# Mean and variance of an edge stage's source rows: ScalarE passes with accumulators in place of VectorE's statistics

### What does this kernel compute?

```python
h = relu(layernorm(x))                       # x: 100000 x 256, float32
q, k, v = h @ Wq + bq, h @ Wk + bk, h @ Wv + bv        # 4 heads of 64
score = einsum('ehd,ehd->eh', q[src], k[dst]) / 8      # 25000 edges, sorted by dst
a = exp(score - segment_max(score, dst)[dst])
agg = segment_sum(v[src] * (a / segment_sum(a, dst)[dst]), dst)
skip = h @ Wskip + bskip
gate = sigmoid(concat([skip, agg, skip - agg]) @ Wg + bg)
r = layernorm(gate * skip + (1 - gate) * agg) * ln_scale + ln_bias
out = x + where(r > 0, r, alpha * r)
```

### Which lines change?

The mean and variance of the source rows are no longer made by VectorE's statistics (four, and four aggregates, in a step). ScalarE makes them in eight passes over 128 x 256 values: four with Identity, whose accumulator is the sum scaled by F^-1.5 (the mean over 16), and four with Square, whose scale and bias subtract the mean and whose accumulator is the variance. VectorE makes the bias of the source rows in an operation of its own, with the factor 16. Groups 0 and 1, whose statistics are taken during the dense stage, stay with VectorE, and so do the destination rows.

```diff
         meta = sb("meta", [P, GF, META])
         rows_idx = sb("rows_idx", [P, GF, 3 * R], i32)
         meta_b = sb("meta_b", [P, 2, META])
+        stat_scr = [setup_scr[:, :], g13_bc[:, :], g23_bc[:, :], wd_sb[:, 0, 0:F]]
         idx_b = sb("idx_b", [P, EU, 3 * R], i32)
         xsrc = sb("xsrc", [P, XR, R * F])
         estats = sb("estats", [P, 2, 2 * R, 6])
...
         split_step = sem("split_step")
         e_stats_ready = sem("e_stats_ready")
         e_mv_ready = sem("e_mv_ready")
+        e_mean_ready = sem("e_mean_ready")
+        e_var_ready = sem("e_var_ready")
         e_mmv_ready = sem("e_mmv_ready")
         e_log_ready = sem("e_log_ready")
         e_seed_ready = sem("e_seed_ready")
...
                 b = j % 2
                 dve.wait_ge(e_stats_ready, g + 1)
                 nc.vector.memset(wait_mark[:, 0:1], 0.0)
-                for r in range(R, R + 1) if e_fix(g, 0) else range(2 * R):
+                for r in range(R, R + 1) if e_fix(g, 0) else range(0 if isinstance(g, int) and g < 2 else R, 2 * R):
                     last = nc.vector.bn_aggr(emom[:, b, r, :], estats[:, b, r, :])
                 last.then_inc(e_mv_ready, 1)
...
                 b = j % 2
                 lo, hi = root_columns(i)
                 dve.wait_ge(e_rstd_ready, i + 3)
+                if lo == 0 and e_past(i, 0):
+                    dve.wait_ge(e_var_ready, R * (i + 1 if not e_fix(i, 2) else G - 2))
+                    nc.vector.scalar_tensor_tensor(out=ebias[:, b, 0:R], in0=emom[:, b, 0:R, 0], scalar=-F ** 0.5, in1=erstd[:, b, 0:R],
+                                                   op0=ALU.mult, op1=ALU.mult)
+                    lo = R
                 nc.vector.scalar_tensor_tensor(out=ebias[:, b, lo:hi], in0=emom[:, b, lo:hi, 0], scalar=-1.0, in1=erstd[:, b, lo:hi],
                                                op0=ALU.mult, op1=ALU.mult).then_inc(e_xbias_ready, 1)
...
                 for n in range(4):
                     if mixed:
                         edge_coefficients(i - 2, j - 2, n)
-                    if loaded_next and not e_fix(i, 2):
-                        edge_stat(i + 2, j + 2, n)
                 if mixed:
                     edge_mix(i - 2, j - 2)
                 if scored:
...
+            def source_mean(g, j, r):
+
+                if r == 0:
+                    act.wait_ge(src_loaded[j % XR], 16 * R * (e_turns(g, j, XR, 0) + 1))
+                    act.wait_ge(e_xbias_ready, g - 1)
+                nc.scalar.activation(stat_scr[r], xsrc[:, j % XR, r * F:(r + 1) * F], ACT.Identity, scale=F ** -1.5,
+                                     accum_out=emom[:, j % 2, r, 0:1]).then_inc(e_mean_ready, 1)
+
+            def source_variance(g, j, r):
+
+                act.wait_ge(e_mean_ready, R * (g - 2) + r + 1)
+                nc.scalar.activation(stat_scr[r], xsrc[:, j % XR, r * F:(r + 1) * F], ACT.Square, scale=-F ** -0.5,
+                                     bias=emom[:, j % 2, r, 0:1], accum_out=emom[:, j % 2, r, 1:2]).then_inc(e_var_ready, 1)
+
             def edge_seed(i, j):
                 b = j % 2
...
                 hi = 3 * R if e_live(i, -2) else 2 * R
                 if e_live(i, 2):
                     act.wait_ge(e_mv_ready, i + 3)
+                if e_live(i, 2) and e_past(i, 0) and not e_fix(i, 2):
+                    act.wait_ge(e_var_ready, R * (i + 1))
                 if e_live(i, -2):
                     act.wait_ge(e_mmv_ready, i - 1)
                 nc.scalar.activation(elog[:, lo:hi], emom[:, b, lo:hi, 1], ACT.Ln, bias=root_add[:, 0:1]).then_inc(e_log_ready, 1)
...
                 scored = e_live(i, -1) and not e_fix(i, -1)
                 if e_live(i, 1) and not e_fix(i, 1) and e_past(i, -1):
                     edge_norm(i + 1, j + 1, 0)
+                sourced = e_live(i, 2) and not e_fix(i, 2)
+                if sourced:
+                    for r in range(R):
+                        source_mean(i + 2, j + 2, r)
                 if edges:
                     edge_keys(i, j, 0)
                 if scored:
                     edge_weights(i - 1, j - 1)
+                if sourced:
+                    for r in range(2):
+                        source_variance(i + 2, j + 2, r)
                 if e_live(i, 0):
                     edge_copy(i, j, 0)
                 if e_live(i, 1) and not e_fix(i, 1):
...
                     edge_copy(i, j, 1)
                 if e_live(i, 1):
                     edge_norm(i + 1, j + 1, 1)
+                if sourced:
+                    for r in range(2, R):
+                        source_variance(i + 2, j + 2, r)
                 if edges:
                     edge_keys(i, j, 1)
                 if e_live(i, 1):
```

### What does the profiler show before the change?

One profiled execution on the slowest core, in us unless ns is written; L12 is line 12 of the kernel. 1 busy time (PEld: TensorE's weight loads), 2 busy tenths in 40 slices (PEclk: granted clock), 3 DMA queues, 4 the chain that ended last, 5 costly groups with the idle time before them and its releaser, 6 DMA issues. The chain is left out here.

```text
span 2150.3 us, 41260 instructions
## 1 busy us (share of the span) xinstructions
PE 2018.5 (94%) x9820; PEld 1435.8 (67%) x9820; DVE 2041.9 (95%) x6429; ACT 1777.1 (83%) x4625; POOL 1458.1 (68%) x1793
## 2 busy tenths in 40 slices
PE   5899999999999999999998999999999999999991
PEld 4677777777777777777775666676676666666660
DVE  7899999999999999999997699999999999999986
ACT  4899999999999999999996576777776776767762
POOL 4766666656565656666787578777888787888834
PEclk9999999999999999999998999999999999999995
DMA  4699999999999999999998323333333333333311
GB/s 148 162 281 280 271 279 277 276 270 277 280 272 282 280 274 279 274 273 281 291 309 225 108 86 113 111 110 107 106 106 110 110 110 108 103 111 110 111 67 49
DMA packets 124090, 412.77 MB, mean 192 GB/s; under 512 B 22080, under 2 KB 23444, under 8 KB 123984
## 3 DMA queue, kind: packets, MB, share of 16 engines
q0 software_dynamic: 56976, 177.29, 38.6%
q1 hardware_dynamic: 67008, 234.41, 28.4%
HBM read 259.41 MB, written 155.48 MB: 193 GB/s over the span
## 5 line engine op out<-in xcount | busy, mean ns | idle before, releaser
L1429 PE MATMUL y_ps<-wd_sb,hTe 128*128 128x257 f32 x3136 | 792.2, 395 | 0.0
L1429 PEld LDWEIGHTS y_ps<-wd_sb,hTe 128*128 128x128 f32 x3136 | 567.5, 191 | 150.5 <-issue 84.4
L1210 ACT ACTIVATE xn<-xt,xbias,rsqrt 128x256 f32<-128x256 f32 x784 | 406.6, 589 | 24.6 <-DVE xbias L663 19.7
L433 POOL TENSOR_TENSOR rsqrt<-rsqrt,nhalf 128x8 f32<-128x8 f32 (+1 forms) x200 | 329.7, 1648 | 15.7
L1248 ACT ACTIVATE prodT<-y_ps 128x256 f32<-128x256 f32 x784 | 288.3, 372 | 5.7 <-PE y_ps L1429 5.7
L431 POOL TENSOR_TENSOR rsqrt<-moments,guard 128x8 f32<-128x8 f32 (+1 forms) x200 | 40.7, 204 | 369.9 <-DVE moments L654 359.1
L507 POOL DMA_INDIRECT xt<-in_x,idx_b x197 | 249.9, 1269 | 59.4 <-issue 57.7
L645 DVE BATCH_NORM_STATS2 xstats<-xt 128x6 f32<-128x256 f32 x784 | 273.9, 411 | 4.3 <-DMA xt<-in_x 4.3
L613 POOL DMA_INDIRECT out_rows<-ut,idx_b x197 | 228.3, 1159 | 53.2 <-issue 53.2
L743 DVE TENSOR_TENSOR wy<-y_ps,lns_bc 128x514 f32<-128x514 f32 x392 | 248.0, 673 | 8.4 <-ACT prodT L1248 8.4
L500 POOL DMA_INDIRECT xsrc<-in_x,idx_b x196 | 215.4, 1099 | 58.9 <-issue 53.6
(11 more groups left out here) (196 smaller groups left out, 4004.4 us busy)
## 6 DMA issues: line engine op xcount, KB each, us to landing
xt<-in_x SPq DMA_DIRECT2D x196, 512.0 KB, 6.7
ut<-in_x POOLq DMA_DIRECT2D x100, 512.0 KB, 7.0
out_rows<-ut SPq DMA_DIRECT2D x100, 512.0 KB, 5.8
vs<-in_x POOLq DMA_DIRECT2D x96, 512.0 KB, 7.0
out_rows<-vs SPq DMA_DIRECT2D x96, 512.0 KB, 5.7
states<-acc SPq DMA_DIRECT2D x49, 536.0 KB, 2.8
xt<-in_x,idx_b POOLq DMA_INDIRECT x197
out_rows<-ut,idx_b POOLq DMA_INDIRECT x197, 2.5
```

The source lines that it names most:

```text
L433: nc.gpsimd.tensor_tensor(rsqrt2[:, b, lo:hi], rsqrt2[:, b, lo:hi], nhalf[:, lo:hi], ALU.pow).then_inc(rsqrt_ready, 1)
L1210: last = nc.scalar.activation(xn[:, b, r * F:(r + 1) * F], xt[:, j % XS, r * F:(r + 1) * F], ACT.Identity, bias=xbias[:, b, r:r + 1], scal ...
L1429: last = nc.tensor.matmul(y_ps[:, r, 0:F + 1], hT[:, b, (C * r + c) * P:(C * r + c + 1) * P], wd_sb[:, c, :], start=False, stop=(c == C - 1))
```

### What were the times without the change?

| | |
|---|---|
| time, median of 3 runs | 2152.66 us (2150.66 to 2154.15) |
| profiled execution: its time, its span | 2152.04 us, 2150.3 us |
| busy over the span | TensorE 94%, VectorE 95%, ScalarE 83%, GpSimd 68% |
| busy in 1500 to 1700 us (edge stage) | TensorE 199.00 us, VectorE 193.02, ScalarE 142.11, GpSimd 160.90 |
| granted TensorE clock in 1500 to 1700 us | 1.00 of full speed |

### Did it help?

Change in run time: +0.18%.

The changed kernel takes 2156.14 us (median of 16 runs, 2151.45 to 2163.08) against 2152.47 us (median of 16, 2149.21 to 2155.01) for the kernel before: ratio 1.0018, 95% interval 1.0009 to 1.0026. It is slower by about 3.7 us, with the interval clear of no change. The profiled execution took 2156.28 us, its span 2154.6 us, 4.3 us more than the span before.

The account below looks back on a forecast made before the run. TensorE was taken to bound the edge stage. To the kernel before, the prediction added about 5 us of overrun and near 5 us at loop turns, less perhaps 3 us given back: 2159 us, range 2148 to 2174.

Parts of the forecast that it names:

- VectorE's saving is not on the path: Edge stage: removing VectorE's statistics saves about 2.1 us a step, near 98 us, uncounted because TensorE sets the pace.
- The way to the other side: Edge stage: passes fit wholly into ScalarE's waits, VectorE's slack closes TensorE's gaps at stage start and loop turns; 2143 us.
- the passes overrun by 0.1 us in every step, about 5 us: Before ScalarE's first copy of the values: two squares overrun the wait by some 0.1 us, about 5 us in 47 steps.
- The reading that there is no slack: Usual step: ScalarE's second copy ends at 1613.66, TensorE's biases needing it start at 1613.83, so the overrun reaches TensorE.
- About 1 us a turn, five turns, near 5 us: Turns of the edge loop: ScalarE comes late and its catch-up waits are filled, costing about 1 us at each of five.
- Small gaps that VectorE caused give back perhaps 3 us: Edge stage: small gaps caused by VectorE shrink once it is relieved, returning perhaps 3 us.
- The price of a pass: ScalarE in the edge stage: each statistics pass, overlapped, estimated at 0.4 us, 3.2 to 3.5 us a step.

### Why was the prediction right, and which sizes were off?

The forecast was 2159 us, between 2148 and 2174, with slower by over 0.2% as the likeliest (0.52); the kernel took 2156.14 against 2152.47 us, 0.18% more (0.09 to 0.26). That is the way that was forecast, but on its median within 0.2%, to which the forecast gave 0.33.

**The main cause.** The passes of ScalarE in the step after each jump of the edge loop make its second copy of the values (of four in a step) late, and TensorE, which sets the pace, waits for that copy: 5.7 us in three waits, against 3.5 before. With VectorE keeping the statistics in the first step of each pass through the loop (four of 49 steps: its entry and the three after a jump) the kernel took 2147.68 us and the three waits came to 1.4 us; with ScalarE taking them in those four steps alone it took 2154.07 us and the waits came to 5.8; the kernel before took 2151.18 us beside these two. The sum over the trace agrees: of 4.33 us, 3.63 lie in the three steps with a jump, about 2 us as longer waits and some 1.7 as a stretch at half clock behind the first of them.

**"VectorE's saving is not on the path": right for the usual step.** The usual step stayed at 18.94 us, and with the statistics on neither engine steps 1 to 18 still took 18.94 us. The saving itself was put too high, 2.1 us a step and near 98 us in all: VectorE's busy time fell by 1.1 us a step (12.04 us in 200), since the forecast added up durations of instructions that overlap, and the statistics had filled time between short operations that wait for one another. Off the usual path the saving has a use: at a jump VectorE is late too, and ScalarE had waited 1.57 us for its segment maximum. With the passes kept away from the jump, the steps there took 19.43 to 19.48 us and not 20.0 to 20.5, and that kernel was 0.19% faster than before. The way to the other side that the forecast named, passes that fit wholly and 2143 us, had this effect right in kind and too large.

**That the passes overrun by 0.1 us in every step, about 5 us: the place was right, the size wrong.** The means took 1.78 us (1.55 forecast) and the two squares 0.98 (0.9 forecast), yet the first copy came only 0.05 us later, the second 0.04 and TensorE's biases 0.01. The reading that there is no slack was nearly right: before, 0.17 us lay between the end of the second copy and the biases, and where TensorE waits for that copy it is 0.14. All 44 usual steps together lost 0.44 us, step 0 apart. That there is no more room was shown by moving one more square ahead of the first copy: nearly every step grew by 0.4 to 0.5 us, and the kernel took 2176.61 us.

**"About 1 us a turn, five turns, near 5 us": right mechanism, wrong count, and a size that agrees in part by luck.** The edge loop jumps back three times, and the jumps cost 2.06, 0.90 and 0.67 us. The first is larger because TensorE ran at a granted clock of 0.50 for about 3.4 us after its wait, so that its key matmuls took 3.14 us and not 1.98; the forecast had no term for the clock. The second and third show the wait alone.

**"Small gaps that VectorE caused give back perhaps 3 us": too much.** Only step 0, the first of the edge stage with products to make, gained, 0.81 us: TensorE's wait for VectorE's products there fell from 4.59 to 3.67 us. And 1.07 us were lost ahead of step 0, where nothing was changed. Two sizes that were too high (5 and 5, measured 0.4 and 3.6) and a return that was too high (3, measured 0.8) cancelled in part and left the forecast 3 us too slow; that it came so near is luck in part.

The price of a pass was nearly right, 0.4 us forecast against starts 0.40 us (Identity) and 0.49 us (Square) apart. The Trainium skill, in "ScalarE: Activation LUTs", section "What ACT_TABLE_LOAD costs", gives 186 ns plus 0.833 ns an element with immediate operands and about 93 ns more for each operand read per partition: an estimate of 399 and 492 ns from that page for 256 elements. This trace agrees with 405 and 504 ns.

### What carries over to other kernels?

Work moved from one full engine to another costs nothing only where the receiving engine's waits are as long as the work, and such waits are also its reserve for catching up. Look at the steps that are not usual, the jumps of a loop first: there the reserve is needed, and four steps of 49 decided between 0.18% slower and 0.19% faster. Before counting on a relieved engine, see which engine is full beside it, here TensorE at 199 of 200 us.

### What did the runs show of the hardware that was not expected?

- The jump of the loop costs ScalarE 2.0 to 2.3 us in which it issues nothing (2.33 before, 2.05 after, at the first jump), VectorE 1.8 to 1.9 on average (5.5 us in three jumps before, 5.8 after). The Trainium skill, in "Runtime: NRT & Kernel Launch", section "Instruction fetch mechanics", says that a taken branch to a page that is not held makes the engine fetch it first; the gaps fit that, but no run here took the branch away.
- A wait of TensorE of 1.93 us was followed by some 3.4 us at half clock (0.50 of full, 1.2 GHz), one of 1.90 us in the same execution was not. The 16 runs of the changed kernel spread over 11.6 us, those of the kernel before over 5.8, and in the changed kernel the time goes with the mean granted clock of the run: the four runs at 0.984 took 2151.45 to 2152.63 us, as long as the kernel before, and the four at 0.980 or 0.981 took 2156.28 to 2163.08. That the clock falls after these waits in some executions and not in others would fit this; where it fell is on record for the profiled executions alone, so how much of the 3.7 us is the clock's stays open.
- Work taken away can make GpSimd slower. With the source statistics on neither engine, and ScalarE's wait for the gathered rows moved to where they are read, its issues for source rows grew from 1087 to 1552 ns on average in one window, and the kernel from 2151.38 to 2196.91 us. VectorE's relief alone does not do it: with the statistics on ScalarE the issues took 1086 ns. Issues that began within VectorE's operations over 1024 or 1056 elements took 1.60 us on average, others 1.06, which fits that the way the two lists fall beside each other sets GpSimd's pace. The Trainium skill, in "SBUF — State Buffer", section "SBUF: two separate sides", describes a port pair that VectorE's operations with two SBUF inputs and GpSimd's that read SBUF take in turns; the longer issues are in line with it, but 55 of the 207 that began within such an operation took no more than 1.1 us, and no run isolates it.
